# Reordering a tile's turn on TensorE in an attention layer with a quantised FFN

## The diff under test

The FFN product of tile T-3 moves from the middle of the turn's scores to the turn's end, behind the weighted sum. On VectorE the eviction of the FFN product moves from between the second and the third score eviction to behind the weighted sum's eviction, and the second normalisation moves there with it. On SyncE's queue the transposes of the probabilities move ahead of the transpose of the quantised rows and of the store.

```diff
@@ tensor
                 for it in range(NST):
-                    for j in range(4):
-                        scores(b, it, j)
-                    if it >= 3:
-                        ffn(T0 + it - 3)
-                    for j in range(4, 8):
+                    for j in range(8):
                         scores(b, it, j)
                     if it >= 1:
                         attend(T0 + it - 1)
+                    if it >= 3:
+                        ffn(T0 + it - 3)
@@ vector
                     row_term(T)
                     if it >= 2:
                         norm1(T - 2)
-                    if it >= 3:
-                        f_out(T - 3)
                     scores_out(T, 2)
                     scores_out(T, 3)
                     neg_max(T)
                     if it >= 2:
                         quant(T - 2)
-                    if it >= 3:
-                        norm2(T - 3)
                     if it >= 1:
                         attn_out(T - 1, it >= 2)
+                    if it >= 3:
+                        f_out(T - 3)
+                        norm2(T - 3)
@@ sync
                 for it in range(NST):
+                    p_turn(T0 + it)
                     if it >= 2:
                         aq_turn(T0 + it - 2)
                     if it >= 3:
                         out_store(T0 + it - 3)
-                    p_turn(T0 + it)
```

## The program it belongs to

```python
Q, K, V = x @ W1 + b1, x @ W2 + b2, x @ W3 + b3
attn = softmax(einsum('bse,bte->bst', Q, K) / sqrt(1024))
x = layernorm(x + einsum('bst,bte->bse', attn, V) @ W4 + b4)
# the FFN: ternary weight, activations quantised to 8 bits for each row
w_quant = clip(round(weight / w_scale), -1, 1)          # w_scale = mean(abs(weight)) + 1e-8
a_quant = round(clip(x / a_scale * 127, -128, 127))     # a_scale = max(abs(x), each row) + 1e-8
y = einsum('bsi,oi->bso', a_quant, w_quant) * (w_scale * a_scale / 127)
x = layernorm(x + y)
```

## The kernel as it stood

| what | value |
|---|---|
| lowest of three runs | 2521.44 us |
| the profiled execution's own time | 2521.75 us |
| its span, slowest core (core 2) | 2519.7 us |
| spans of the eight cores | 2512.4 to 2519.7 us |
| busy TensorE (matmul) | 2468.3 us, 98% |
| busy VectorE | 1590.4 us, 63% |
| busy ScalarE | 500.4 us, 20% |
| chain that ended last: share of TensorE | 92% |
| score matmuls (L397), 4096 | 904.0 us busy |
| weighted-sum matmuls (L423), 4096 | 894.5 us busy |
| FFN matmuls (L410), 992 | 224.2 us busy |

### One profiled run, no edit

The page is one execution under the profiler, slowest core; times in us unless marked ns, Lnnn a source line. Parts: engine busy times, 40 slices in busy tenths (PEclk is TensorE's granted clock), DMA queues, the critical chain, the costliest instruction groups (busy, mean ns, idle before and its releaser), DMA issues.

```text
span 2519.7 us, 34009 instructions; the slowest of 8 cores (2512.4 to 2519.7 us)
## 1 busy us (share of the span) xinstructions
PE 2468.3 (98%) x11449; PEld 1116.0 (44%) x11449; DVE 1590.4 (63%) x3130; ACT 500.4 (20%) x638; POOL 268.7 (11%) x226
## 2 busy tenths in 40 slices
PE   7989999999999999999999999999999999999998
PEld 3434444444444444444444444444444444444443
DVE  2736656666666666666667575666666666666666
ACT  1123121111111111121122212111111111111112
POOL 2000011111111111111100001111111111111110
PEclk9989999999999999999999999999999999999999
DMA  9953043433433333334578102333433333333332
GB/s 162 195 157 101 14 85 87 88 85 84 84 84 84 84 84 84 84 84 84 105 155 173 49 9 68 85 86 88 86 87 86 87 86 85 87 90 87 84 80 63
DMA packets 404153, 229.25 MB, mean 91 GB/s; under 512 B 342800, under 2 KB 377616, under 8 KB 403472
## 3 DMA queue, kind: packets, MB, share of 16 engines
q1 hardware_dynamic: 367376, 149.22, 26.3%
q0 software_dynamic: 36320, 75.51, 14.9%
q10 hardware_dynamic: 288, 2.36, 0.3%
HBM read 113.78 MB, written 54.53 MB: 67 GB/s over the span
## 4 chain that ended last, share of the span: by engine, by line
PE 92%; DMA 4%; DVE 1%; issue 1%; ACT 0%; SPq 0%; POOL 0%; DVEq 0%; ACTq 0%; POOLq 0%
PE ps L397 35%; PE ps L423 35%; PE ps L410 8%; PE ps L334 6%; PE ps L246 4%; PE ps L319 2%; DMA xT<-xf 2%; PE ps L472 1%; PE ps L229 1%; DMA wsa<-wt 1%; DMA w2s<-w2t 1%; PE ps L191 1%; SPq L1363 0%; DMA aqT<-aqb 0%; ACT Pb L1161 0%
## 5 line engine op out<-in xcount | busy, mean ns | idle before, releaser
L397 PE MATMUL ps<-xT,qtt 128*128 128x512 bf16 x4096 | 904.0, 379 | 3.9 <-DVE VP L742 2.0
L423 PE MATMUL ps<-VP,PT 128*128 128x512 bf16 x4096 | 894.5, 379 | 1.1 <-DVE attn L890 1.1
L397 PEld LDWEIGHTS ps<-xT,qtt 128*128 128x128 bf16 x4096 | 400.5, 98 | 488.1 <-issue 5.7
L423 PEld LDWEIGHTS ps<-VP,PT 128*128 128x128 bf16 x4096 | 400.8, 98 | 484.6 <-issue 1.6
L768 DVE TENSOR_SCALAR_CACHE_REDUCE scor<-ps 128x1024 f32<-128x1024 f32 x256 | 312.5, 1222 | 278.7 <-PE ps L397 270.3
L1161 ACT ACTIVATE Pb<-scor,stats 128x4096 bf16<-128x4096 f32 x64 | 237.4, 3710 | 359.8 <-DVE stats L843 359.8
L890 DVE SCALAR_TENSOR_TENSOR attn<-ps,stats,r2b 128x512 f32<-128x512 f32 x128 | 96.1, 750 | 206.0 <-PE ps L423 190.0
L410 PE MATMUL ps<-wqT,aqT 128*128 128x512 fp8e4 x992 | 224.2, 379 | 1.1 <-DMA aqT<-aqb 1.1
L1143 ACT ACTIVATE stats<-stats,epsln 128x1 f32<-128x1 f32 x63 | 18.6, 295 | 1038.8 <-DVE stats L787 1038.8
L1283 POOL TENSOR_TENSOR r2b<-r2b,bob 128x1024 f32<-128x1024 f32 x64 | 150.0, 2344 | 431.4 <-DVE junk L777 431.4
L1304 POOL DMA_DIRECT2D r2b<-xt x64 | 36.9, 577 | 1443.4 <-DVE attn L890 1199.8
(11 more groups left out here) (165 smaller groups left out, 1636.1 us busy)
## 6 DMA issues: line engine op xcount, KB each, us to landing
r2b<-xt POOLq DMA_DIRECT2D x64, 512.0 KB, 5.0
out<-x SPq DMA_DIRECT2D x63, 512.0 KB, 3.0
xT<-xf POOLq DMA_DIRECT2D x16, 1024.0 KB, 25.5
qts<-VP SPq DMA_DIRECT2D x32, 512.0 KB, 8.1
qtt<-qts POOLq DMA_DIRECT2D x64, 256.0 KB, 5.1
wsa<-wt SPq DMA_DIRECT2D x8, 512.0 KB, 12.4
wst<-wt SPq DMA_DIRECT2D x8, 512.0 KB, 3.8
PT<-Pb SPq DMA_TRANSPOSE x256, 3.1
```

The source lines that it names most:

```text
L397: mm = e.matmul(ps[:, j % 4, :], qtt[:, i % 2, c, :], xT[:, c, j * TBW:(j + 1) * TBW], start=(c == 0), stop=(c == 7))
L423: mm = e.matmul(ps[:, 4 + h, :], PT[:, c, :], VP[:, c, h * TBW:(h + 1) * TBW], start=(c == 0), stop=(c == NST - 1))
```

## On the chip

The edit hardly moved the run time (+0.22%).

The changed kernel took 2527.11 us in the median of 20 runs, the kernel before 2522.82 us in the median of 20. Two of these runs and four of those before took over 4% longer, a state in which the cores of one die show a lower clock, and no comparison here uses such runs. The medians of the others are 2526.67 and 2522.61 us; their ratio on record is 1.0022, with a 95% interval of 1.0011 to 1.0032. That is slower by some 3 to 8 us: a small loss, but clear of the noise. The profiled execution took 2524.37 us, its slowest core (core 5) 2522.8 us.

A forecast was written before the change was run, and what follows sets the result against it. The prediction took TensorE to bound the tile loop, busy for all of 600 us, with steady turns unchanged. It added 3.1 us and 1.5 us for two ends to 2521.4 us, giving 2526 us, range 2515 to 2548 us.

The forecast's parts named there:

- The steady turns: Loop over tiles: VectorE's chain behind the FFN product leaves about 0.5 us of slack, so turns keep their 31.08 us.
- the release: Start of a turn: freeing the first score bank after its eviction, taking VectorE's chain from 6.3 us to 6.4 us.
- The end of batch 1: FFN products of tiles 28 and 29 share one transposed buffer; the second waits for a transpose, adding 3.1 us.
- The last tiles: Very end of the kernel: tile 62's normalised rows wait for the later store of tile 60, put at 1.5 us.

## Review

### Why the prediction was near in the sum and wrong in two of its three terms

The main cause of the outcome: the last turns of the two batches together lose 2.5 us on a mean core, net of what they give back; the other 62 turns lose nothing. The largest single piece is a wait of 3.36 to 3.40 us at the end of batch 1, where two FFN products that now follow each other share one transposed buffer. What failed in the forecast is that it booked such a wait at its own length, without the clock behind it and without a later wait that gives part of it back, and that it took a store for the cause at the very end. With the last turn of each batch put back into the old order the kernel took 1.000 (0.999 to 1.001) of the time before; with only those two turns in the new order it took 1.0024 (1.0006 to 1.0041). The whole change took 1.0022 (1.0011 to 1.0032) at first and 1.0013 (1.0002 to 1.0023) beside these two.

**The steady turns: right.** The forecast was that VectorE's chain behind the FFN product would free the first score bank 6.4 us after the product, 0.5 us ahead of TensorE's need. Measured: 6.41 us to the end of the score eviction, where the forecast without the release had 6.3 us, and 0.50 us ahead; the first 31 turns of batch 1 took 940.27 to 940.28 us on every core before and after. The chain added up because each of its pieces stood in the trace of before with the same operands. Nothing was won either: there was no idle time in these turns to win.

**The end of batch 1: the wait was sized right, its worth was not.** The step was that the second of two FFN products on one transposed buffer waits 3.1 us (taken from the transposes of the probabilities), and that this goes into the sum as it stands. The wait is there, at 3.36 to 3.40 us on every core with the new ends. But it isn't the price. On 14 of 24 cores the stretch that holds it grew by a further 1.7 to 2.9 us, TensorE running at the lower clock behind the wait (a product of 6.40 us instead of 3.62 us on one core); the stretch became 4.7 us longer in the mean. And behind it the next batch's projections became 2.7 us shorter (206.8 against 209.5 us). Of these, 1.0 us is that the rows of tile 31 were waited for less (1.4 us in the mean instead of 2.5), 0.6 us are other waits in the projections, and 1.1 us is that TensorE ran less at the lower clock behind such waits. Net: 2.0 us. The prediction looked for the wait that the change adds and not for those that stood behind it already; a term that is added ahead of an existing wait has to be booked against that wait. With the transpose taken off the one buffer the wait ahead of tile 29 fell to 1.68 us, and the later waits took most or all of it back: batch 1's first scores to batch 2's took 1203.1 us, against 1203.8 us with the one buffer.

**The last tiles: wrong in the cause and too large.** The step was that tile 62's normalised rows wait for the store of tile 60, at 1.5 us, a size with no row behind it. They don't: in the trace after, the store landed 0.3 us before VectorE's statistics were ready, and these released ScalarE's normalisation at 2491.28; VectorE was late because it does tile 60's eviction and normalisation first. That lost 1.8 us. The forecast missed that the change also wins here: before, the last weighted sum waited 1.13 us for the bank of the one before it, and tile 60's FFN product now stands between the two; the stretch up to that sum became 1.3 us shorter. Net: 0.5 us, a third of the forecast. This account is read from the traces, where the two stretches repeat on every core to 0.4 us; no run changed one of these steps alone.

**The sum.** 4.6 us were forecast (from 2521.4 to 2526 us), and the medians over the comparable runs differ by 4.1 us (2526.67 against 2522.61). That is partly luck: the two terms came to 2.0 and 0.5 us on a mean core instead of 3.1 and 1.5. The time is that of the slowest of eight cores, whose measured loss runs from 0.5 to 5.8 us in one comparison and from 2.8 to 8.1 us in the other by their intervals. Beside the other versions on one chip the slowest core's span grew by 4.6 us with the change (2526.9 against 2522.3 us, means of 8 and 24 runs, give or take 1.1) and a mean core's by 3.1 us, while the part of the launch beyond the slowest span shrank from 2.4 to 1.6 us; what that part is made of no run shows. So whether the slowest core loses more than a mean one was not settled; what was settled is that the loss doesn't come from the steady turns or from the kernel's start. Every run moved the lists of TensorE, VectorE and SyncE together, so what each of the three orders costs alone stays open.

### What to carry to other kernels

In a software pipeline, a reorder that is free in the steady state, as this one was in 62 of 64 turns, can still be paid for at the ends: write out the last two turns in the new order and look for two uses of one buffer, or of one bank, that now stand back to back, and for those that no longer do. Before a new wait goes into the sum, look down the same engine for the next wait that exists already: it may take the new one in, or take back what a repair saves, as the wait for tile 31's rows did here. When the bound engine is busy for 600 of 600 us, no order of its work can win more than its waits at the ends, which the table of waits lists.

### What the runs showed of the hardware that was not expected

The same wait of TensorE, 3.36 to 3.40 us, was followed by the lower clock on 14 of 24 cores and not on the other ten; behind a wait of 1.68 us at the same place none of eight cores lost clock there. Ahead of tile 31's product the length of the wait didn't decide it either: over all profiled executions the shortest wait with the lower clock behind it was 2.40 us, and the longest without was 3.70 us. Where the clock fell it cost up to 2.9 us, nearly as much as the wait itself.

The start of the kernel, which waits for loads, differs by up to 17 us between cores of one execution (295.6 to 312.5 us to the first score matmul), though all cores run the same instructions; such a spread is larger than the effect that was looked for, and only the stretches behind it showed the cause. Where no load is waited for they repeat closely: 971.57 to 971.59 us on all 24 cores with the new ends.
